# Row maxima of one head over all keys, their turn a unit later, and five smaller moves in an attention and expert kernel

## The chip, the cores and the metric

One Trainium2 chip, all 8 cores, each with its own share of the tokens and no exchange between cores. The metric is the device time of one execution in microseconds, that of the slowest core. Engines are called by the profile's names: PE (TensorE), PEld (its weight loads), DVE (VectorE), ACT (ScalarE), POOL (GpSimd), SP (SyncE, which only issues DMAs here).

## The reference

Attention with 16 heads of 8 columns over 1024 keys, a residual and a layer norm, then 8 experts with the two best taken for each token, a residual and a layer norm.

```python
x = layernorm(x + attn(x, w_qkv, w_out))     # x: (4, 1024, 128), float32
x = layernorm(x + ffn(x, router_w, w13, w2))
# attn: softmax(q @ k.T / sqrt(8)) @ v, then @ w_out
# ffn: top 2 of 8 experts, silu(gate) * up, I = 256
```

## The kernel before

Each core takes 512 tokens of one batch row, in 2 groups of 256, and all 1024 keys. A group is 2 tiles of 128 tokens. Heads go in pairs: 8 pairs and 2 groups make 16 pair-groups, called `pg`. A pair-group has four units, numbered through as n from 0 to 63 (so unit 4p is the first of pair-group p).

**Layout.** Q and K stand with one head in a strip of 32 rows of the array: 8 columns, each split in a high and a low part, in three products, and a fourth row for each that carries the shift (the row maximum, subtracted inside the product so that the exponential can't overflow). `QX` and `KX` hold them; their rows are filled by DMAs from `q_parts` and `k_parts` (`lay_q`, `lay_k`). Of pair-group 0 they are made in place. A pair of heads takes strips 0 and 1, or 2 and 3 (`slot_of`), and the pair two ahead has the other two.

**Three chains run side by side over the units.**
- Maxima, 8 units ahead (AHEAD): `score_max(m)` on PE multiplies a tile of 128 tokens with half the keys, 512, for both heads: two products, one per head and PSUM bank. DVE (`find_max`) reduces both banks in one instruction of 1024 elements to two maxima. After four units `join_max` takes the larger of the two halves, `turn_max` transposes the row maxima, and SP brings them into the shift rows of QX with two small DMAs (`load_shift`).
- Scores: `score(n)` on PE makes keys by tokens for both heads, four products of 256 columns. ACT exponentiates each head's bank of 512 columns (`exponentiate_head`). There are three banks for them up to unit 55 (TAIL = 56), so score n+1 waits for the first exponential of n. At the first unit of a pair-group `score` also waits for the shift (`shift_in`).
- Values, 2 units behind (LAG): `times_v(n)` is 16 products of 128 columns that use all 128 rows of the array. ACT copies the finished outputs of a pair-group (`copy_out`) at its unit 4p+1, between the two exponentials.

The maxima have two buffers of two banks; turned outputs (`turn_out`, after units 18, 34 and 50) and the output projection (unit 42) use the same two. From unit 56 on all three double banks serve the scores.

**PE's order** is written out by hand: in iteration n `score(n)`, `score_max(n + 8)`, `times_v(n - 2)`. Products of zeros (`idle_products`, 6 after units 0 and 1, where there are no values yet) keep PE at work. The experts follow as one dense stretch of products on PE.

**Other queues.** ACT also casts the experts' weights to their high part, one expert each at n = 4, 8, ... 32 (`high_weights`); POOL subtracts for the low part (`low_weights`), and earlier makes the low parts of Q and K (`low_part`). SP holds, in this order: the first inputs, two experts, Q's rows, then for each pair-group its shift, and behind the first of them the rows of K's low part and Q's second group, behind the second K's second group.

```python
for head in range(2):                       # score_max, before
    rows = slice((slot + head) * SLOT, (slot + head + 1) * SLOT)
    tokens = QX[rows, at, g * G:(g + 1) * G]...[:, tile]
    last = nc.tensor.matmul(target[:, head * BANK:(head + 1) * BANK], tokens,
                            KX[rows, at, half * BANK:(half + 1) * BANK], ...)
```

Of the kernel before, what the change touches and what calls it, by code (L numbers as in the profile page):

```python
# [22 lines left out]
ALU = mybir.AluOpType  # L23
# [4 lines left out]
P = 128  # L28
# [33 lines left out]
IDLE_STEP = 6  # L62
IDLE_FIRST = 14
# [94 lines left out]
def tail_buffer(n):  # L158

    return (n - TAIL + len(MAX_FILLS)) % MAX_BUFFERS if n < TAIL + MAX_BUFFERS else MAX_BUFFERS if n == TAIL + MAX_BUFFERS else tail_buffer(n - BUFFERS)  # L160
# [13 lines left out]
def post_ln_block(nc, head_rows, xT, xres, w_qkv, w_out, router_t, w13, w2, out):  # L174
    with ExitStack() as ctx:
# [34 lines left out]
        maxima = sb("maxima", [P, 2, 2, 2, GT])  # L210
# [131 lines left out]
        def _(sp):  # L342
# [30 lines left out]
            for pg in range(PGS):  # L373
                load_shift(pg)
                if pg == 0:
                    for t in K_TERMS:
                        if K_PART[t] == 1:
                            lay_k(sp, 0, t)
                    for t in Q_TERMS:
                        lay_q(sp, 1, t)  # L380
# [22 lines left out]
        def _(pool):  # L403
# [20 lines left out]
            def low_weights(e):  # L424
# [15 lines left out]
            for e in range(NX):  # L440
                low_weights(e)
# [8 lines left out]
        def _(pe):  # L450
# [24 lines left out]
            def score_max(m):  # L475
# [12 lines left out]
                target = wide[max_buffer("maxima", m)]  # L488
                for head in range(2):
# [6 lines left out]
            def score(n):  # L496
# [4 lines left out]
                if j == 0:  # L501

                    pe.wait_ge(shift_in, (pg + 1) * 2 * 16)
# [5 lines left out]
                elif n < TAIL + MAX_BUFFERS:  # L509
                    kind, last_fill = MAX_FILLS[n - TAIL - MAX_BUFFERS]  # L510
# [156 lines left out]
            for n in range(-AHEAD, TAIL):  # L667
                if n >= 0:
                    score(n)
                score_max(n + AHEAD)  # L670
                if n + AHEAD in LATE_AT:
                    project_late(LATE_AT.index(n + AHEAD))
                if n == IDLE_FROM:
                    pe.wait_ge(zero_ready, 1)
# [4 lines left out]
                else:  # L679
                    if n == AT_TURN + 1:  # L680
                        times_v(n - LAG - 1)
                    if n >= LAG:
# [41 lines left out]
        def _(act):  # L724
# [35 lines left out]
            def high_weights(e):  # L760
                act.wait_ge(experts_in[e], 2 * 16)
                nc.scalar.copy(w13_hi[:, e, :], w13_in[:, e % WBUF, :]).then_inc(w_high, 1)  # L762

# [32 lines left out]
            for n in range(-AHEAD, ENTRIES):  # L796
# [20 lines left out]
                if n % 4 == 0 and 0 < n // 4 <= NX:  # L817
                    high_weights(n // 4 - 1)
# [26 lines left out]
        def _(dve):  # L845
# [14 lines left out]
            def find_max(m):  # L860
# [3 lines left out]
                nc.vector.tensor_reduce(maxima[:, pg % 2, half, :, tile], wide[max_buffer("maxima", m)][:, :].rearrange("p (h k) -> p h k", h=2),  # L864
                                        AX_X, ALU.max).then_inc(max_done, 1)

            def join_max(pg):

                dve.wait_ge(max_done, (pg + 1) * UNITS)

                need(dve, max_turned, pg - 1)
# [256 lines left out]
```

## Time and profile before

| | |
|---|---|
| median of 3 executions | 152.67 us (152.58 to 153.6) |
| the profiled execution | 153.6 us |
| its spans, slowest and fastest core | 151.5 us (core 3), 148.0 us (core 0) |
| PE busy | 133.9 us (88%) |
| DVE busy | 119.5 us (79%) |
| ACT busy | 98.2 us (65%) |
| POOL busy | 25.6 us (17%) |

The span runs from the first to the last instruction of a core; the device time has a little more around it. A busy PE is not PE at its peak, since its records overlap. The stage from 18 to 97 us holds the 64 units; experts fill the rest to the end. Rows of a timeline give start and length in us; "x2" in them merges neighbours of one kind, and what stands in brackets is idle time before it and what ended it.

### The profile page before, as it was taken

The page shows a single profiled execution, that of the slowest core. Times are in us where ns is not written, and L with a number is a line of the kernel's source. Part 1 is how long each engine was busy: PE and PEld are TensorE (multiplying, and loading weights), DVE is VectorE, ACT ScalarE, POOL GpSimd, SP SyncE. Part 2 cuts the span into 40 slices and gives each one's busy share as a digit, 9 for nine tenths or more (in the row PEclk, how much of TensorE's full clock was granted, in tenths as well). Part 3 has the DMA queues.
Part 4 walks back from the last instruction along what each step waited for, and adds up shares of the span by engine and source line. Part 5 has one row for each costly group of instructions (what it writes and reads, how often), then busy time and mean ns, then how long its engine had stood idle before and what let it go on. Part 6 is the DMA issues. An engine that isn't in the chain of part 4 may idle for free.

```text
span 151.5 us, 4447 instructions; the slowest of 8 cores (148.0 to 151.5 us)
## 1 busy us (share of the span) xinstructions
PE 133.9 (88%) x1822; PEld 96.7 (64%) x1822; DVE 119.5 (79%) x239; ACT 98.2 (65%) x186; POOL 25.6 (17%) x35
## 2 busy tenths in 40 slices
PE   7889989898889888889799999898999999999950
PEld 5223646454556555555565655586899999999950
DVE  5179966999999999999999999943178786466872
ACT  3445435999998999998889868979643671322100
POOL 7916300203321330330000100010010100001001
PEclk9999955999999999999999999999999999999996
DMA  4581549074153300000000000000000000000000
GB/s 91 148 160 52 123 111 187 4 209 107 23 176 108 100 9 0 5 1 5 0 5 3 4 1 5 0 5 4 0 0 2 4 0 0 0 4 0 35 2 35
DMA packets 6211, 6.54 MB, mean 43 GB/s; under 512 B 1648, under 2 KB 4208, under 8 KB 6192
## 3 DMA queue, kind: packets, MB, share of 16 engines
q1 hardware_dynamic: 5408, 5.87, 15.5%
q10 hardware_dynamic: 784, 0.40, 1.3%
q8 instruction: 14, 0.23, 0.6%
q14 instruction: 5, 0.04, 0.1%
HBM read 4.20 MB, written 0.26 MB: 29 GB/s over the span
## 4 chain that ended last, share of the span: by engine, by line
PE 44%; ACT 19%; issue 14%; DVE 13%; DMA 6%; POOL 1%; POOLq 0%; DVEq 0%; ACTq 0%
ACT probs L765 14%; DVE maxima L864 9%; PE psO L536 7%; PE wide L518 6%; PE psO L663 5%; PE wide L621 5%; PE wide L492 4%; PE wide L622 4%; PE wide L623 4%; PE psM L518 2%; DMA xT_sb<-xT 2%; DMA w_qk_sb<-w_qkv 2%; PE psO L454 2%; DMA KX<-k_parts 2%; ACT w_hi L762 2%
## 5 line engine op out<-in xcount | busy, mean ns | idle before, releaser
L864 DVE TENSOR_REDUCE maxima<-wide 128x2 f32<-128x1024 f32 x64 | 75.4, 1209 | 4.0 <-PE wide L492 3.5
L765 ACT ACTIVATE probs<-wide 128x512 f32<-128x512 f32 x74 | 42.9, 603 | 8.5 <-PE psM L518 5.1
L536 PE MATMUL psO<-probs,VX 128*32 128x128 f32 x1024 | 40.6, 280 | 0.8 <-ACT oT_sb L774 0.5
L518 PE MATMUL wide<-QX,KX 32*128 32x256 f32 x180 | 32.0, 331 | 5.2 <-ACT probs L765 3.2
L492 PE MATMUL wide<-KX,QX 32*128 32x512 f32 x128 | 33.0, 515 | 1.5 <-DMA KX<-k_parts 0.7
L536 PEld LDWEIGHTS psO<-probs,VX 128*32 128x32 f32 x1024 | 24.6, 110 | 10.9 <-ACT probs L765 4.3
L518 PEld LDWEIGHTS wide<-QX,KX 32*128 32x128 f32 x180 | 19.4, 188 | 15.4 <-ACT probs L765 10.1
L765 ACT ACTIVATE probs<-psM 128x512 f32<-128x512 f32 x38 | 22.9, 602 | 3.0 <-PE wide L518 2.7
L518 PE MATMUL psM<-QX,KX 32*128 32x256 f32 x76 | 19.4, 335 | 2.7 <-ACT probs L765 2.0
L833 ACT ACTIVATE silu_sb<-wide 128x512 f32<-128x512 f32 x16 | 9.6, 599 | 18.7 <-PE wide L623 18.5
L621 PE MATMUL wide<-x1T_hi,w_hi 128*128 128x256 f32 x64 | 19.7, 307 | 0.0
L622 PE MATMUL wide<-x1T_lo,w_hi 128*128 128x256 f32 x64 | 18.0, 282 | 0.0
L623 PE MATMUL wide<-x1T_hi,w_lo 128*128 128x256 f32 x64 | 18.0, 282 | 0.0
L426 POOL TENSOR_TENSOR w_lo<-w_in,w_hi 128x512 fp32r<-128x512 f32 x8 | 10.2, 1274 | 40.1 <-ACT w_hi L762 40.1
L518 PEld LDWEIGHTS psM<-QX,KX 32*128 32x128 f32 x76 | 11.5, 189 | 7.6 <-ACT probs L765 5.9
L492 PEld LDWEIGHTS wide<-KX,QX 32*128 32x128 f32 x128 | 12.6, 195 | 5.8 <-DVE maxima L864 2.5
L1027 DVE TENSOR_TENSOR hT<-wide,silu_sb 128x512 f32<-128x512 f32 x16 | 10.8, 688 | 6.3 <-ACT silu_sb L833 5.0
L432 POOL TENSOR_TENSOR var<-moment,minus_half 128x2 f32<-128x2 f32 x4 | 2.8, 695 | 58.1 <-DVE moment L919 58.1
L621 PEld LDWEIGHTS wide<-x1T_hi,w_hi 128*128 128x128 f32 x64 | 12.2, 190 | 0.6 <-issue 0.6
L663 PE MATMUL psO<-w_sb,hT 128*128 128x128 f32 x92 | 12.2, 275 | 0.0
L622 PEld LDWEIGHTS wide<-x1T_lo,w_hi 128*128 128x128 f32 x64 | 12.2, 191 | 0.0
L623 PEld LDWEIGHTS wide<-x1T_hi,w_lo 128*128 128x128 f32 x64 | 12.1, 190 | 0.0
(120 smaller groups left out, 138.0 us busy)
## 6 DMA issues: line engine op xcount, KB each, us to landing
w_in<-w SPq DMA_DIRECT2D x8, 256.0 KB, 3.1
w_sb<-w SPq DMA_DIRECT2D x8, 128.0 KB, 3.3
KX<-k_parts SPq DMA_DIRECT2D x3, 256.0 KB, 3.7
xT_sb<-xT SPq DMA_DIRECT2D x2, 256.0 KB, 3.3
QX<-turned_max SPq DMA_DIRECT2D x32, 1.0 KB
QX<-q_parts SPq DMA_DIRECT2D x3, 128.0 KB, 2.5
KX<-k_parts ACTq DMA_DIRECT2D x2, 128.0 KB, 2.5
xres_sb<-xres SPq DMA_DIRECT2D x1, 256.0 KB, 2.8
```

The source lines that it names most:

```text
L426: nc.gpsimd.tensor_tensor(w13_lo[:, e, :], w13_in[:, e % WBUF, :], w13_hi[:, e, :].bitcast(F32), ALU.subtract).then_inc(w_split, 1)
L492: last = nc.tensor.matmul(target[:, head * BANK:(head + 1) * BANK], tokens, KX[rows, at, half * BANK:(half + 1) * BANK], start=True, stop= ...
L518: last = nc.tensor.matmul(score_bank(n, head)[:, k * G:(k + 1) * G], KX[rows, at, keys], QX[rows, at, g * G:(g + 1) * G], start=True, stop ...
L536: last = nc.tensor.matmul(psO[at:at + VCOLS, pg % 2 * P:(pg % 2 + 1) * P], VX[:, j * KT + k, 2 * pair + head, :], probs[:, n % PBUF, head ...
L621: nc.tensor.matmul(target, high, high_t, start=True, stop=False)
L622: nc.tensor.matmul(target, high, low_t, start=False, stop=False)
L623: return nc.tensor.matmul(target, low, high_t, start=False, stop=True)
L663: last = nc.tensor.matmul(y_bank(f, t), hT[:, f % HBUF, blk, t * P:(t + 1) * P], w2_sb[:, e, blk, :], start=(blk == 0), stop=(blk == BLOCK ...
L765: nc.scalar.activation(probs[:, n % PBUF, head * KT:(head + 1) * KT].rearrange("p h t -> p (h t)"), score_bank(n, head), ACT.Exp, scale=SC ...
L833: nc.scalar.activation(silu_sb[:, f % SILUS].rearrange("p b t -> p (b t)"), psB[f % BUFFERS][:, 0:BANK], ACT.Silu).then_inc(silu_done, 1)
L864: nc.vector.tensor_reduce(maxima[:, pg % 2, half, :, tile], wide[max_buffer("maxima", m)][:, :].rearrange("p (h k) -> p h k", h=2), AX_X, ...
L1027: nc.vector.tensor_tensor(hT[:, f % HBUF], psB[f % BUFFERS][:, BANK:2 * BANK].rearrange("p (b t) -> p b t", b=BLOCKS), silu_sb[:, f % SILU ...
```

## The change

- For pair-groups from 1 on, `score_max` takes one head and all 1024 keys: `half` is now the head, and both products have the same 32 rows and the same tokens. `find_max` reduces 1024 elements to one maximum, straight into `row_max`. The joins go, except that of pair-group 0, which is as before.
- `turn_max(p)` is issued on DVE after the first maxima unit of the next pair-group (m = 4p + 4), not after the last of its own.
- `score` no longer waits for the shift at the first unit of a pair-group (0 and those from TAIL on still do). PE waits for it in the iteration before, n = 4p - 1, ahead of `times_v`.
- The rows of K's low part of the first group are sent by ACT's queue, behind the read of the fourth late projection, not by SP's behind the first shift.
- Five products of zeros ahead of score 0 and five behind it.
- POOL casts the experts' weights itself, ahead of its subtraction; ACT's casts go.
- In the tail, the third double bank (`wide[2]`) is used by score 57 and waits for the exponentials of unit 55 only; the late maxima buffer goes to score 58.

```diff
 def tail_buffer(n):
-    return (n - TAIL + len(MAX_FILLS)) % MAX_BUFFERS if n < TAIL + MAX_BUFFERS else ...
+    early, late = (max_buffer(*fill) for fill in MAX_FILLS[-MAX_BUFFERS:])
+    return (early, MAX_BUFFERS, late)[(n - TAIL) % BUFFERS]
...
                 if pg == 0:
-                    for t in K_TERMS:
-                        if K_PART[t] == 1:
-                            lay_k(sp, 0, t)
                     for t in Q_TERMS:
                         lay_q(sp, 1, t)
...
-            def low_weights(e):
+            def split_weights(e):
+                pool.wait_ge(experts_in[e], 2 * 16)
+                nc.gpsimd.tensor_copy(w13_hi[:, e, :], w13_in[:, e % WBUF, :]).then_inc(w_high, 1)
                 pool.wait_ge(w_high, e + 1)
...
+                if pg > 0:
+                    head = half
+                    rows = slice((slot + head) * SLOT, (slot + head + 1) * SLOT)
+                    tokens = QX[rows, at, g * G:(g + 1) * G].rearrange("p (i t) -> p t i", t=GT)[:, tile]
+                    for half in range(2):
+                        last = nc.tensor.matmul(target[:, half * BANK:(half + 1) * BANK], tokens,
+                                                KX[rows, at, half * BANK:(half + 1) * BANK], start=True, stop=True)
+                    last.then_inc(keys_scored, 1)
+                    return
...
-                if j == 0:
-
+                if j == 0 and (n == 0 or n >= TAIL):
                     pe.wait_ge(shift_in, (pg + 1) * 2 * 16)
...
-                elif n < TAIL + MAX_BUFFERS:
-                    kind, last_fill = MAX_FILLS[n - TAIL - MAX_BUFFERS]
+                elif n == TAIL + 1:
+                    pe.wait_ge(exp_done, exp_count(TAIL - 1) - (1 if single_of(TAIL - 1, 1) == 0 else 0))
+                elif n < TAIL + BUFFERS:
+                    kind, last_fill = MAX_FILLS[(n - TAIL) // 2 - MAX_BUFFERS]
...
             for n in range(-AHEAD, TAIL):
+                if n == IDLE_FROM:
+                    pe.wait_ge(late_read, 2)
+                    idle_products(IDLE_WAIT, psO[:, 0:G])
                 if n >= 0:
                     score(n)
+                if n == IDLE_FROM:
+                    idle_products(IDLE_WAIT, psO[:, 0:G])
                 score_max(n + AHEAD)
...
-                if n == IDLE_FROM:
-                    pe.wait_ge(zero_ready, 1)
...
+                    if n % PER_PAIR == PER_PAIR - 1 and 0 < n < TAIL - 1:
+                        pe.wait_ge(shift_in, ((n + 1) // PER_PAIR + 1) * 2 * 16)
                     if n >= LAG:
                         times_v(n - LAG)
...
-            def high_weights(e):
-                act.wait_ge(experts_in[e], 2 * 16)
-                nc.scalar.copy(w13_hi[:, e, :], w13_in[:, e % WBUF, :]).then_inc(w_high, 1)
...
-                if n % 4 == 0 and 0 < n // 4 <= NX:
-                    high_weights(n // 4 - 1)
+                if n + AHEAD == LATE_AT[LATE_PARTS]:
+                    for t in K_TERMS:
+                        if K_PART[t] == 1:
+                            lay_k(act, 0, t)
...
+                if pg > 0:
+                    head = half
+                    if v == 0:
+                        need(dve, max_turned, pg - 1)
+                    nc.vector.tensor_reduce(row_max[:, pg % 2, tile, head:head + 1], wide[max_buffer("maxima", m)][:, :],
+                                            AX_X, ALU.max).then_inc(max_done, 1)
+                    return
...
-                    if m % UNITS == UNITS - 1:
-                        join_max(m // UNITS)
-                        turn_max(m // UNITS)
+                        join_first()
+                        turn_max(0)
+                    if m % UNITS == 0 and m > UNITS:
+                        turn_max(m // UNITS - 1)
+                    if m == ENTRIES - 1:
+                        turn_max(PGS - 1)
```

## Rows read from the trace of the kernel before

**Rows 1.** Cores view: core, its span in us, mean granted clock.

```profile
core 3: 151.5 us, clock 0.970
...
core 7: 149.6 us, clock 0.987
```

**Rows 2.** Stages of core 3: busy us by engine, granted clock, DMA.

```profile
22.00:27.00 5.00, 4.81 (x60) 2.78 (x56) 3.17 (x3) 2.94 (x6) 0.00 (x0) 0.58 0.75 157
```

**Rows 3.** Groups, core 3: form, count, busy us, mean ns, idle before.

```profile
L864 DVE TENSOR_REDUCE maxima<-wide 128x2 f32<-128x1024 f32 x64 | 75.4, 1209 | 4.0 <-PE wide L492 3.5
...
L762 ACT CAST w_hi<-w_in 128x512 fp32r<-128x512 f32 x8 | 5.0, 622 | 0.0
...
L872 DVE TENSOR_REDUCE row_max<-maxima 128x4 fp32r<-128x8 f32 x16 | 2.6, 164 | 0.6
```

**Rows 4.** Timeline, core 3: start, us, engine, form; scores 4, 24, 28, 56.

```profile
26.97 0.35 PE L518 MATMUL wide<-QX,KX 32*128 32x256 f32 x1 [0.19 <-ACT probs L765]
...
53.19 0.35 PE L518 MATMUL psM<-QX,KX 32*128 32x256 f32 x1 [0.20 <-ACT probs L765]
...
58.34 0.35 PE L518 MATMUL wide<-QX,KX 32*128 32x256 f32 x1 [0.20 <-ACT probs L765]
...
95.85 0.50 PE L518 MATMUL wide<-QX,KX 32*128 32x256 f32 x4
```

**Rows 5.** Timeline, core 3, no cast: scores 44, 45, 47 and 48.

```profile
79.92 0.38 PE L518 MATMUL wide<-QX,KX 32*128 32x256 f32 x2
...
81.11 0.38 PE L518 MATMUL psM<-QX,KX 32*128 32x256 f32 x1
...
81.55 0.64 PE L536 MATMUL psO<-probs,VX 128*32 128x128 f32 x16
81.65 0.60 ACT L765 ACTIVATE probs<-psM 128x512 f32<-128x512 f32 x1
82.26 0.27 ACT L774 COPY oT_sb<-psO 128x128 f32<-128x128 f32 x1
...
83.57 0.38 PE L518 MATMUL wide<-QX,KX 32*128 32x256 f32 x2
...
84.86 0.35 PE L518 MATMUL psM<-QX,KX 32*128 32x256 f32 x1
```

**Rows 6.** Timeline, core 3: maxima products, two queued together, one alone.

```profile
8.72 0.74 PE L492 MATMUL wide<-KX,QX 32*128 32x512 f32 x4
...
11.15 0.51 PE L492 MATMUL wide<-KX,QX 32*128 32x512 f32 x2 [0.63 <-DVE KX L853]
```

**Rows 7.** Timeline, core 3: values, and the turn behind them.

```profile
66.64 0.65 PE L536 MATMUL psO<-probs,VX 128*32 128x128 f32 x16
...
67.21 0.66 PE L580 MATMUL wide<-ident,oT_sb 128*128 128x128 f32 x4
```

**Rows 8.** Timeline, core 0, TensorE: the first scores.

```profile
17.43 0.38 PE L518 MATMUL psM<-QX,KX 32*128 32x256 f32 x1
...
18.59 0.50 PE L492 MATMUL wide<-KX,QX 32*128 32x512 f32 x2 [0.66 <-DMA KX<-k_parts]
19.02 0.83 PE L454 MATMUL psO<-zero_sb 128*128 128x256 bf16 x6
19.78 0.38 PE L518 MATMUL wide<-QX,KX 32*128 32x256 f32 x1
...
23.46 0.35 PE L518 MATMUL wide<-QX,KX 32*128 32x256 f32 x1 [0.19 <-ACT probs L765]
```

**Rows 9.** Timeline, core 3: score 57.

```profile
96.89 0.50 PE L518 MATMUL wide<-QX,KX 32*128 32x256 f32 x4 [0.54 <-DVE maxima L864]
```

**Rows 10.** Timeline, core 3: first turn, and the score behind it.

```profile
14.80 0.25 DVE L879 STREAM_TRANSPOSE turned_max<-row_max 128x64 f32<-128x64 f32 x1
...
18.20 0.18 PEld L518 LDWEIGHTS psM<-QX,KX 32*128 32x128 f32 x1 [0.29 <-DMA QX<-turned_max]
```

**Rows 11.** DMA issues, core 3: count, size, median us to landing.

```profile
out<-out_sb SPq DMA_DIRECT2D x2, 128.0 KB, 1.7
```

More of the change, by code:

```diff
@@ L62 @@
 IDLE_STEP = 6
+IDLE_WAIT = 5
 IDLE_FIRST = 14
@@ L158, in tail_buffer @@
 def tail_buffer(n):
-    return (n - TAIL + len(MAX_FILLS)) % MAX_BUFFERS if n < TAIL + MAX_BUFFERS else MAX_BUFFERS if n == TAIL + MAX_BUFFERS else tail_buffer(n - BUFFERS)
+    early, late = (max_buffer(*fill) for fill in MAX_FILLS[-MAX_BUFFERS:])
+    return (early, MAX_BUFFERS, late)[(n - TAIL) % BUFFERS]
 def exp_count(n):
@@ L209, in post_ln_block @@
         probs = sb("probs", [P, PBUF, 2 * KT, G])
-        maxima = sb("maxima", [P, 2, 2, 2, GT])
+        maxima = sb("maxima", [P, 2, 2, GT])
         row_max = sb("row_max", [P, 2, GT, SQUARE], F32R)
@@ L440, in _ @@
             for e in range(NX):
-                low_weights(e)
+                split_weights(e)
             root(0)
@@ L863, in find_max, with join_first @@
                 dve.wait_ge(keys_scored, m + 1)
-                nc.vector.tensor_reduce(maxima[:, pg % 2, half, :, tile], wide[max_buffer("maxima", m)][:, :].rearrange("p (h k) -> p h k", h=2),
+                if pg > 0:
[5 more added lines that the diff above has]
+                    return
+                nc.vector.tensor_reduce(maxima[:, half, :, tile], wide[max_buffer("maxima", m)][:, :].rearrange("p (h k) -> p h k", h=2),
                                         AX_X, ALU.max).then_inc(max_done, 1)
-            def join_max(pg):
-                dve.wait_ge(max_done, (pg + 1) * UNITS)
-                need(dve, max_turned, pg - 1)
-                nc.vector.tensor_reduce(row_max[:, pg % 2].rearrange("p t c -> p c t")[:, 0:2], maxima[:, pg % 2].rearrange("p f h t -> p h t f"),
+            def join_first():
+                dve.wait_ge(max_done, UNITS)
+                dve.wait_ge(row_max_cleared, 1)
+                nc.vector.tensor_reduce(row_max[:, 0].rearrange("p t c -> p c t")[:, 0:2], maxima.rearrange("p f h t -> p h t f"),
                                         AX_X, ALU.max).then_inc(row_max_ready, 1)
             def turn_max(pg):
-                dve.wait_ge(row_max_ready, pg + 1)
+                if pg == 0:
+                    dve.wait_ge(row_max_ready, 1)
+                else:
+                    dve.wait_ge(max_done, (pg + 1) * UNITS)
                 need(dve, shift_in, pg * 2 * 16)
@@ L997, in _ @@
                     if m == UNITS - 1:
-                        dve.wait_ge(row_max_cleared, 1)
-                    if m % UNITS == UNITS - 1:
-                        join_max(m // UNITS)
-                        turn_max(m // UNITS)
+                        join_first()
[4 more added lines that the diff above has]
+                        turn_max(PGS - 1)
                 if n in TURN_AT:
```

## The prediction

> **What bounds the kernel now.** I read the cores view first, then the busy time by stage, then the timeline of a few units. The slowest core of the profiled execution, core 3, spans 151.5 us, and its mean clock is the lowest; core 7 takes 149.6 us [rows 1]. The stages say where the difference is: from 22 to 27 us the granted clock of core 3 is 0.58, so most of that stretch ran at 1.2 GHz and not at 2.4 [rows 2]. It fell after TensorE had stood still between the first scores and the maxima product that waits for K's rows. So the base for an undisturbed execution is 149.6, and for this one 151.5. The time measured around it is 153.6, so 2.1 us lie outside the span; the median, 152.67, lies between the two bases plus 2.1 (151.7 and 153.6).
>
> Then the groups. VectorE's 64 reductions take 1209 ns each [rows 3], the largest share of any engine but TensorE, and it looks like the bound. The timeline says otherwise for most pairs. From score 24 to score 28, one pair of heads, 5.15 us pass [rows 4]; four reductions and the join and turn fit in less than that, and TensorE waits for ScalarE at both ends of it. A cast on ScalarE is in that pair. Where there is none, the pair takes 84.86 - 79.92 = 4.94 us [rows 5]. The whole stretch from score 4 to score 56 is 95.85 - 26.97 = 68.9 us [rows 4]: 8 pairs with a cast at 5.15, 5 without at 4.94, and 3.0 us for three turns of outputs, a turn of attention, a projection and the delays behind them.
>
> Inside a unit: the score starts, values follow 0.44 us later (81.55 - 81.11), the first exponential starts at 0.54 (81.65 - 81.11), takes 0.60, and the next score starts 1.19 us after the last (81.11 - 79.92) [rows 5]. TensorE itself would be done sooner: after values, the next product that waits for nobody comes 67.21 - 66.64 = 0.57 us later [rows 7]. So its own floor is 0.44 + 0.57 = 1.01 us a unit, and about 0.18 us a unit is slack. That slack is what the change draws on.
>
> **One head over all keys.** Before, the two products of a maxima unit belong to two heads, which lie in different 32-row strips of the array, and they run side by side. After, for all units from 4 on, both products have the same head, so the same strip, and the second must follow the first. What a second 512-column product in an occupied strip costs is shown at the start of the kernel: two units queued together last 0.74 us, one lasts 0.51 [rows 6], so 0.23 us. No stretch of the trace shows a maxima product beside scores with a strip of its own occupied twice, so the bounds are 0 (it hides beside the score's strips) and 0.23; I take 0.23, since values use all rows and now come 0.44 us after the score, just as long as the maxima pair needs alone (0.51 less the end that overlaps). The floor becomes 1.24 us a unit, which is more than the 1.19 of the loop through ScalarE.
>
> The Trainium skill, TensorEngine Tiling (Array Packing), Key Properties, speaks against this edit: it is different tiles that load weights and multiply in parallel; the 0.23 us of a second pair in strips already taken agree with it [rows 6]. The Trainium skill, TensorE: Matmul & The Clock Gate, section "Wait — 56ns, not 53.3ns?", gives 512 columns about 0.216 us start to start; with that for 0.23 the sum below would end some 0.6 us lower, an estimate.
>
> There is a second effect in unit 4p+1. ScalarE's copy of outputs stands between its two exponentials and waits for values: they start at 81.55, the copy at 82.26, and score 47 at 83.57, 2.46 us after score 45 [rows 5]. Values that start 0.23 later push copy, second exponential, next first exponential and score 47 all by 0.23, to 2.69. So a pair becomes 1.24 + 2.69 + 1.24 = 5.17 us, against 5.15 with a cast and 4.94 without.
>
> **Joins, casts, the wait of the scores.** These are gains on engines that then have time to spare. VectorE loses 15 joins of 0.164 us [rows 3] and ScalarE 8 casts of 0.62. The pair without joins and casts is set by TensorE at 5.17, so they bring nothing by themselves; without their removal the pairs with a cast would be longer still. GpSimd takes the casts into its idle time; bounds for one are 0 and, at worst, delay of the next subtraction, far ahead of the experts. The wait for the shift leaves score 4p: score 48 comes 1.29 us after 47, where 1.19 is usual [rows 5], so 0.10 a pair was paid, and it is already out of my 1.24. It is now ahead of values 4p+1; satisfied, it costs between 0 and 0.05, and I take 0.
>
> Sum of the stretch: 8 x (5.17 - 5.15) + 5 x (5.17 - 4.94) = +1.3. Of the 3.0 us of extras I keep 2.6, since VectorE, now behind in nothing, no longer delays the turn at unit 50. So +0.9.
>
> **Zeros.** Core 0 shows the start undisturbed [rows 8]. Six zeros and their end take 19.78 - 19.02 = 0.76, five thus 0.65. Five stand ahead of score 0, and the maxima product ahead of them is 0.23 longer: score 0 moves from 17.43 to 18.31. Then 0.43 for the score, five zeros more, and the next maxima product starts at 19.39 and not at 18.59, where it waited 0.66 for K's rows; that wait is covered. It takes 0.66 to the zeros and these 0.76: score 1 at 20.81, not 19.78. One unit with zeros, 1.43, and two at 1.24 bring score 4 to 24.7 against 23.46: +1.3 us, and nothing later takes it back, as TensorE stays the bound.
>
> **K's low rows.** One DMA of about 0.5 us leaves SP's queue between the first shift and Q's rows and goes behind a V copy on ScalarE. Behind it there wait the last V copy and the first exponentials, both due later. Bounds: 0, and 0.5 later landing; five zeros cover that. SP's three Q transfers start 0.5 earlier. The second turn now waits for the first product of pair 2, so K's second rows go about 2 us later; they are due at unit 8, some 5 us off.
>
> **The end.** Score 57 waited 0.54 us for the last reduction [rows 9]. It now has a bank that the exponentials free, and the last join is gone: -0.5, with bounds 0 and -0.9.
>
> Sum on an undisturbed slowest core: 149.6 + 1.3 + 0.9 - 0.5 = 151.3; with 2.1 outside, 153.4. Against the profiled execution's own 153.6 this is nothing: the change costs 1.7 and the end of the slow clock, 1.9, is given back. Against the median it is +0.5%.
>
> **Rivals.** (a) *The second half is hidden beside the scores.* For it: scores and maxima of four strips together take no longer than maxima alone. Against: rows 6. Then a pair takes 4.94 - 0.10 = 4.84, the stretch 62.9 + 2.6 = 65.5, so -3.4; the start costs 0.5; the end -0.5: 149.6 - 3.4 + 2.1 = 148.3. Chance 0.18. (b) *The halves follow one another, but the copy of outputs is not pushed*, as values are done earlier than I read: a pair is 4 x 1.24 = 4.96, so 13 x 0.21 = 2.7 less: 150.7. Chance 0.15. (c) *The clock falls all the same*, at the start or elsewhere, on some core: +1 to +2.5 on 153.4, say 155.3. For it: gaps between the early products remain. Chance 0.15. (d) *The shift comes too late.* The turn follows the first reduction of the next pair: the second product ends 0.75 after score 4p-4, the reduction 1.25 later, at 2.0. The wait is met at 1.24 + 2.69 + 0.67 = 4.60. So 2.6 us may pass from turn to landing. The two issues and a quiet landing of 1.7 [rows 11] make about 2.5; the one measured under load is 18.20 - 14.80 = 3.4 [rows 10]. At 3.4 TensorE would stall 0.8 us in each of 13 pairs: 153.4 + 10.4 = 163.8. Chance 0.07. My forecast, 153.4, has 0.45, with a range of its own of 152.2 to 154.8.
>
> **How the numbers follow.** About 1% is what a measurement can tell here from no change, so faster means under 151.1 and slower over 154.2. Faster: all of (a), and 0.08 of (b): 0.26. Slower: (d), 0.13 of (c) and 0.13 of the forecast: 0.33. Within: 0.41. The range takes in the forecast, (b), the upper part of (a) and (c): 148.8 to 155.6; it leaves out (d) and most of (a).
>
> **What would show it.** Right: in the timeline the values of a unit start about 0.67 us after its score and not 0.44; the score of 4p+3 comes 2.7 us after that of 4p+1; VectorE has idle time ahead of most reductions, released by maxima products; score 1 is a microsecond later; no core has a low clock at 20 us. Wrong: values still at 0.44 to 0.5 (a); 2.5 us from 4p+1 to 4p+3 (b); granted clock under 1 in a stage (c); TensorE waiting on the turned maxima's transfer ahead of values (d).

## The result, and the profile of the changed kernel

Twelve executions of the changed kernel have a median of 201.09 us (155.0 to 202.15), against 152.75 us for the kernel before (152.2 to 159.72). This number can't be read without its parts: in three executions all cores kept their clock, and these took 155.0, 155.15 and 155.42 us, 1.0143 times the time before (95% interval 1.0081 to 1.0204). In the other nine, one to three cores have a low mean clock, so they spent long at 1.2 GHz: eight of them took 197.24 to 202.15 us, the profiled one, where one core fell for 6.8 us, 158.42.

| | before | after |
|---|---|---|
| median of 3 executions (after: the three undisturbed ones) | 152.67 | 155.15 |
| span of an undisturbed core | 148 to 149.6 | 151.2 to 152.9 |
| score 4 to score 56 | 68.9 | 71.1 |
| score 56 to score 60 | 5.06 | 4.34 |
| PE busy, slowest core | 133.9 (88%) | 144.0 (92%) |
| ACT busy, slowest core | 98.2 (65%) | 95.1 (61%) |

The cores view of the profiled execution: core, span in us, mean granted clock.

```profile
core 1: 155.9 us, clock 0.974
...
core 6: 152.6 us, clock 0.998
```

Core 1 lost its clock at 11.2 us, 2.1 us after TensorE had waited 2.80 us for an input, and had it back at 18.0, before the first scores. The stages of core 1 (busy us by engine, granted clock, DMA share, GB/s):

```profile
11.00:18.20 7.20, 7.19 (x11) 1.86 (x12) 5.43 (x7) 2.25 (x6) 2.53 (x2) 0.53 0.11 29
18.20:20.00 1.80, 1.80 (x11) 1.35 (x12) 1.18 (x2) 1.02 (x2) 0.63 (x1) 1.00 0.02 3
```

All further readings are of core 6, whose clock is full up to 151.9 us. (Every core of every kernel here ends at 1.2 GHz, for the last 0.2 to 3.8 us of its span. That keeps the mean clock of an undisturbed core under 1, and is not counted as a fall below.) Its groups answer to [rows 3]:

```profile
L882 DVE TENSOR_REDUCE row_max<-wide 128x1 fp32r<-128x1024 f32 x60 | 72.7, 1215 | 6.7 <-PE wide L495 6.1
...
L425 POOL CAST w_hi<-w_in 128x512 fp32r<-128x512 f32 x8 | 4.9, 613 | 24.1 <-DMA w_sb<-w 24.0
...
L885 DVE TENSOR_REDUCE maxima<-wide 128x2 f32<-128x1024 f32 x4 | 4.7, 1215 | 1.6 <-PE wide L502 1.6
```

The reductions take as long as they did (1215 ns), only four still write to `maxima`, and VectorE now idles 6.7 us ahead of the 60 others, 6.1 of it for the maxima products. The bound has moved to TensorE, as forecast: VectorE waits for it here, and ScalarE does in the next rows. The timeline of units 5 to 7 answers to [rows 5] (start, length in us):

```profile
27.67 0.38 PE L529 MATMUL wide<-QX,KX 32*128 32x256 f32 x2
27.68 0.50 PE L495 MATMUL wide<-KX,QX 32*128 32x512 f32 x1
...
28.02 0.39 PE L495 MATMUL wide<-KX,QX 32*128 32x512 f32 x1
...
28.35 0.65 PE L547 MATMUL psO<-probs,VX 128*32 128x128 f32 x16
...
28.92 0.38 PE L529 MATMUL psM<-QX,KX 32*128 32x256 f32 x1
...
29.06 0.27 ACT L786 COPY oT_sb<-psO 128x128 f32<-128x128 f32 x1 [0.25 <-PE psO L547]
...
30.36 0.38 PE L529 MATMUL wide<-QX,KX 32*128 32x256 f32 x1
```

The two maxima products of a unit are no longer merged in one row: the second starts 0.34 us after the first and ends at 28.41, 0.73 after the first began, where two in different strips took 0.51 [rows 6]. Values follow 28.35 - 27.67 = 0.68 us behind the score, not 0.44 [rows 5]. ScalarE's copy waits 0.25 us for them, and score 7 comes 30.36 - 27.67 = 2.69 us after score 5. A plain unit is 1.25 us and a pair 5.20, with a cast of weights in it or not. The start answers to [rows 8] and [rows 10]:

```profile
15.26 0.25 DVE L902 STREAM_TRANSPOSE turned_max<-row_max 128x64 f32<-128x64 f32 x1
...
19.31 0.72 PE L455 MATMUL psO<-zero_sb 128*128 128x256 bf16 x5
...
19.96 0.38 PE L529 MATMUL psM<-QX,KX 32*128 32x256 f32 x1
...
20.39 0.72 PE L455 MATMUL psO<-zero_sb 128*128 128x256 bf16 x5
...
22.47 0.38 PE L529 MATMUL wide<-QX,KX 32*128 32x256 f32 x1
...
26.42 0.38 PE L529 MATMUL wide<-QX,KX 32*128 32x256 f32 x1
```

From the turn to score 4 pass 11.16 us. Two more places matter: unit 11, where TensorE stands still for a shift, and the tail, which answers to [rows 9] and has no wait left:

```profile
35.93 0.39 PE L495 MATMUL wide<-KX,QX 32*128 32x512 f32 x1
...
36.72 0.65 PE L547 MATMUL psO<-probs,VX 128*32 128x128 f32 x16 [0.40 <-DMA QX<-turned_max]
...
97.54 0.74 PE L529 MATMUL wide<-QX,KX 32*128 32x256 f32 x8
```

### The profile page after: what moved, and what is told of

The parts are those of the page before. It is cut to its first block, busy times and chain, and to the rows that moved or that the text cites. A ratio compares the mean times of both kernels' runs of the same rounds, so it can differ in the third digit from the quotient of the medians.

```text
span 155.9 us, 4452 instructions; the slowest of 8 cores (151.3 to 155.9 us)
## 1 busy us (share of the span) xinstructions
PE 144.0 (92%) x1832; PEld 97.8 (63%) x1832; DVE 118.0 (76%) x224; ACT 95.1 (61%) x178; POOL 30.3 (19%) x43
## 4 chain that ended last, share of the span: by engine, by line
PE 72%; issue 11%; DMA 7%; ACT 5%; DVE 2%; POOLq 0%; POOL 0%; SPq 0%; DVEq 0%; ACTq 0%
PE psO L547 19%; PE wide L495 12%; PE wide L529 7%; PE psO L674 5%; ACT probs L777 5%; PE wide L632 4%; PE wide L634 4%; PE wide L633 4%; PE psM L529 3%; DMA xT_sb<-xT 3%; DMA w_qk_sb<-w_qkv 2%; PE psO L455 2%; DMA QX<-turned_max 2%; PE wide L502 1%; PE wide L573 1%
## 5 line engine op out<-in xcount | busy, mean ns | idle before, releaser
L882 DVE TENSOR_REDUCE row_max<-wide 128x1 fp32r<-128x1024 f32 x60 | 72.7, 1215 | 7.7 <-PE wide L495 7.1
L495 PE MATMUL wide<-KX,QX 32*128 32x512 f32 x120 | 43.8, 445 | 0.0
L529 PE MATMUL wide<-QX,KX 32*128 32x256 f32 x180 | 30.9, 323 | 0.7
L529 PEld LDWEIGHTS wide<-QX,KX 32*128 32x128 f32 x180 | 18.6, 183 | 9.0 <-ACT probs L777 6.9
L495 PEld LDWEIGHTS wide<-KX,QX 32*128 32x128 f32 x120 | 18.6, 191 | 2.0 <-DVE maxima L885 1.5
L529 PE MATMUL psM<-QX,KX 32*128 32x256 f32 x76 | 18.9, 327 | 0.6 <-ACT probs L777 0.3
L674 PEld LDWEIGHTS psO<-w_sb,hT 128*128 128x128 f32 x92 | 11.3, 191 | 0.1
```

The costliest lines, as they stand in the source:

```text
L495: last = nc.tensor.matmul(target[:, half * BANK:(half + 1) * BANK], tokens, KX[rows, at, half * BANK:(half + 1) * BANK], start=True, stop= ...
L529: last = nc.tensor.matmul(score_bank(n, head)[:, k * G:(k + 1) * G], KX[rows, at, keys], QX[rows, at, g * G:(g + 1) * G], start=True, stop ...
L674: last = nc.tensor.matmul(y_bank(f, t), hT[:, f % HBUF, blk, t * P:(t + 1) * P], w2_sb[:, e, blk, :], start=(blk == 0), stop=(blk == BLOCK ...
L882: nc.vector.tensor_reduce(row_max[:, pg % 2, tile, head:head + 1], wide[max_buffer("maxima", m)][:, :], AX_X, ALU.max).then_inc(max_done, 1)
```

## The experiments

Twelve kernels, on three chips: the first four on one, the next six on another, the last two on a third. Each ratio is to the kernel before on the same chip. "Undisturbed" means a core that did not fall to 1.2 GHz before its end.

**Two heads again.** The changed kernel with only the maxima products, their reductions and the joins put back.

```diff
-                if pg > 0:
-                    head = half
...
-                    for half in range(2):
-                        last = nc.tensor.matmul(target[:, half * BANK:(half + 1) * BANK], tokens, ...
-                    return
                 for head in range(2):
```

> The changed kernel, with only the product of the maxima put back: two heads side by side over half the keys, with the joins; turns, casts, zeros, K's rows and tail stay changed. Theory (the second product in an occupied strip is the loss): values start 0.44 us after their score again, a pair of heads takes 4.85 to 5.0 us and not 5.20, scores 4 to 56 take 66 to 68 us and not 71.2; time about 151.5, within 1% of before. Rival (zeros and the later shift are the loss): 154.5 to 155.5, as the changed kernel.

152.57 us (151.1 to 157.48, 10 executions), ratio 0.9997 [0.9947, 1.0048]. On core 5, undisturbed, a pair takes 4.86 us and the stretch from score 4 to 56 67.6, against 71.1: this edit alone costs 3.5 us. And in nine of ten executions no core has a mean clock under 0.957. In the tenth the four cores of one die have 0.871 to 0.944 and spans up to 155.3 us; by the mean, the lowest was at 1.2 GHz for 2 x (1 - 0.871) x 155.3 = 40 us, in one fall or in several. In the profiled execution cores lose the clock behind stalls and get it back. Core 6, timeline of TensorE at unit 11 and its stages:

```profile
35.35 0.67 PE L538 MATMUL psO<-probs,VX 128*32 128x128 f32 x16 [1.80 <-DMA QX<-turned_max]
...
36.68 1.08 PE L538 MATMUL psO<-probs,VX 128*32 128x128 f32 x16
```

```profile
35.00:40.00 5.00, 4.61 (x70) 2.95 (x74) 2.68 (x5) 2.16 (x5) 3.24 (x4) 0.66 0.10 27
40.00:60.00 20.00, 18.11 (x356) 11.29 (x356) 19.49 (x26) 17.99 (x37) 5.65 (x6) 1.00 0.27 78
```

After a stall of 1.80 us the next values take 1.08 instead of 0.65; the clock falls at 35.8 and is back 3.4 us later. The same happens on core 7 at unit 11 and on four cores at unit 47, for 3.4 or 6.8 us. But all eight cores stand still at both places, for 0.6 to 1.8 and 0.9 to 1.2 us, and ten of these sixteen stalls have no fall behind them, one of 1.16 us among them. The length of a stall alone does not decide.

**One head alone.** The kernel before with only the products, reductions and joins of the change.

```diff
+                if pg > 0:
+                    head = half
...
+                    for half in range(2):
+                        last = nc.tensor.matmul(target[:, half * BANK:(half + 1) * BANK], tokens, ...
+                    return
                 for head in range(2):
```

> The kernel before with one part of the change alone: products of one head over all keys, reduced straight into the row maxima, no joins but the first. Theory: values 0.67 us after the score; every pair takes about 5.2 us, with or without a cast; scores 4 to 56 take 71 us and not 68.9, the start loses 0.7; time 155 to 156, 1.5 to 2% slower than before. Rival (the second product is hidden and something else slowed the changed kernel): 152 to 153.

208.16 us (206.01 to 210.67, 6 executions), ratio 1.350 [1.338, 1.362], with a low core in every execution. Undisturbed cores of the profiled one span 150.6 to 151.5 us (with 2.5 outside about 154, a little under the 155 to 156 expected), and a pair takes 5.23 with a cast of ScalarE in it as without. In each execution one to three cores are far longer. The cores view, and the stages of core 1:

```profile
core 1: 208.4 us, clock 0.656
core 2: 151.2 us, clock 0.992
```

```profile
15.00:20.00 5.00, 4.43 (x29) 3.13 (x28) 4.50 (x6) 2.56 (x6) 1.94 (x2) 1.00 0.48 120
20.00:60.00 40.00, 40.00 (x378) 20.32 (x378) 23.67 (x24) 21.93 (x44) 5.07 (x4) 0.51 0.31 84
60.00:100.00 40.00, 40.00 (x396) 20.80 (x398) 23.39 (x26) 22.32 (x45) 5.08 (x4) 0.50 0.04 11
100.00:147.00 47.00, 47.00 (x466) 24.75 (x460) 28.14 (x35) 23.32 (x47) 0.70 (x1) 0.50 0.01 2
147.00:163.00 16.00, 16.00 (x189) 12.19 (x188) 4.06 (x26) 10.01 (x13) 0.72 (x1) 0.50 0.01 2
163.00:200.00 37.00, 36.95 (x323) 36.37 (x323) 24.34 (x81) 13.59 (x23) 2.12 (x3) 0.99 0.01 5
```

The clock falls at the first scores, at 20.5 us, 0.7 us behind a stall of 0.57, and comes back at 163.9, in the experts. All this time the records show TensorE busy for 40.00 of 40.00 us. A unit takes 2.17 us there. So the edit of the maxima products by itself makes both losses: 1.25 us a unit where the clock is full, and a core that stays at 1.2 GHz once it is there.

**No zeros.** The changed kernel with `IDLE_WAIT = 0`.

```diff
-IDLE_WAIT = 5
+IDLE_WAIT = 0
```

> The changed kernel without the ten products of zeros around the first score. Theory: they lie on the path, 1.1 to 1.3 us: from the turn of the first maxima to score 4 takes about 10 us and not 11.2; time 153.8 to 154.1. Rival (they keep the clock up and pay for themselves): a core's granted clock falls at about 20 us again, and the time is no lower than the changed kernel's.

208.05 us (205.68 to 211.47, 6 executions). Undisturbed cores span 150.1 to 152.0, about 1 us less than with the zeros, and need 10.1 to 10.3 us from the first turn to score 4, not 11.16. So the zeros cost 0.9 to 1.0 us, and the theory is right about the path. But two to five cores of every execution stay low, so the time follows the rival. In the profiled one core 6 falls at 21.8 us until 151.5; cores 1 and 7 fell at 21.0 and 20.3 and were back after 3.4 us, so the loop of one head does get its clock back at times. Core 4 falls at 35.54, at the end of a stall of 0.80 us at unit 11, and stays low until 151.6:

```profile
core 4: 197.6 us, clock 0.702
```

```profile
35.45 1.05 PE L547 MATMUL psO<-probs,VX 128*32 128x128 f32 x16 [0.80 <-DMA QX<-turned_max]
```

The zeros thus seem to spare falls at the first scores.

**One product.** The changed kernel without the second product of each maxima unit; half of the keys are not looked at for them.

```diff
-                    for half in range(2):
-                        last = nc.tensor.matmul(target[:, half * BANK:(half + 1) * BANK], tokens, ...
+                    last = nc.tensor.matmul(target[:, 0:BANK], tokens, KX[rows, at, 0:BANK], start=True, stop=True)
```

> The changed kernel with the second of the two maxima products left out from pair-group 1 on (half of the keys is not looked at, so row maxima are partly of old scores); the reductions keep their size. It prices the product by itself. Theory: the unit falls from 1.25 to 1.19 us, where the loop through ScalarE bounds it, a pair from 5.20 to 4.85, scores 4 to 56 from 71.2 to 66, time 149 to 150. Rival (the copy of outputs or VectorE set the pace): 5.1 or more a pair, 154 us.

179.92 us (176.04 to 181.2, 4 executions), where 149 to 150 was expected. At full clock a unit takes 1.19 us and a pair 4.84, as expected: the second product is what takes a unit to 1.25. The time is that of the clock. But all eight cores of the profiled execution lose the clock, all first around unit 11 or unit 47, for 6.8 to 99 us. Units 11 and 47 take 1.89 and 2.30 us on core 0: TensorE is faster again and stands still longer for the shift. So a single product a unit, with nothing queued behind it in its strip, does not protect the clock either.

**Full-array zeros in every unit.** The changed kernel with three products of zeros on all 128 rows, 256 columns each, ahead of each maxima product from pair-group 2 on. They are useless work, written to the bank that the maxima product then overwrites.

```diff
+                if pg > 1:
+                    idle_products(3, target[:, 0:G])
```

> The changed kernel with three more products of zeros over all rows and columns of the array (128x128, 256 columns) ahead of each maxima product from pair-group 2 on. It is slower on purpose, 0.6 us more in each of 56 units at full clock. Theory (the clock stays low because single strips are little work for the array, not because TensorE waits): a core whose clock falls gets it back within some 10 us and all cores have a mean clock over 0.95; time 180 to 195. Rival (it has nothing to do with the amount of work): cores stay at 1.2 GHz to the experts, 240 us or more.

198.69 us (198.44 to 199.22, 4 executions), above the 180 to 195 expected, since a unit takes 2.10 us and not 1.85. What counts is the clock, in the cores view:

```profile
core 0: 195.0 us, clock 0.994
...
core 6: 195.4 us, clock 0.991
```

No core lost it, in any of the four executions (the lowest mean is 0.991). The theory of too little array work wanted that, but the run does not separate it from the stalls: with units of 2.10 us the shift is never late, unit 11 takes 2.10 like the others, and so the stall is gone too. No core fell here, so nothing is shown of how a fallen core would have fared.

**Casts alone.** The kernel before with the casts of the experts' weights on GpSimd.

```diff
             def low_weights(e):
+                pool.wait_ge(experts_in[e], 2 * 16)
+                nc.gpsimd.tensor_copy(w13_hi[:, e, :], w13_in[:, e % WBUF, :]).then_inc(w_high, 1)
                 pool.wait_ge(w_high, e + 1)
...
-                if n % 4 == 0 and 0 < n // 4 <= NX:
-                    high_weights(n // 4 - 1)
```

> The kernel before with one part alone: the experts' casts on GpSimd. Theory: with two heads side by side ScalarE's loop set the pace of the 8 pairs with a cast, so they fall from 5.15 to 4.95 to 5.0 us, where VectorE bounds them with join and turn; scores 4 to 56 take 67.4 to 67.9 and not 68.9; 0.6 to 0.9% faster. Rival (VectorE set the pace all along): no change.

151.66 us (150.32 to 153.61, 10 executions), ratio 0.9939 [0.9898, 0.998]. Pairs with a cast go from 5.15 to 4.94 us, the stretch from 68.9 to 67.8. In the changed kernel, where TensorE sets a pair at 5.20, it has nothing to shorten.

**Two heads, and no stalls at units 11 and 47.** "Two heads again" with two more edits: the loads of experts 2 to 7 are spread, one behind each shift, and the turns of pairs 3 and 12 stand where they stood before the change.

```diff
+EARLY_TURNS = (0, 3, 12)
...
-                if pg == 2:
-                    for e in range(2, WBUF):
-                        load_expert(e)
+                if 2 <= pg < WBUF:
+                    load_expert(pg)
...
-                if 3 <= pg < 3 + NX - WBUF:
-                    e = WBUF + pg - 3
+                if WBUF <= pg < NX:
+                    e = pg
...
+                    if m % UNITS == UNITS - 1 and m // UNITS in EARLY_TURNS:
+                        turn_max(m // UNITS)
```

> Two heads side by side, as in e1, and the two stalls that e1's trace shows ahead of values taken away: experts 2 and 3 are loaded behind different shifts and not both behind shift 2, so that shift 3 doesn't queue behind them (unit 11 took 1.98 to 2.91 us), and turns 3 and 12 are made at their own pair-group's last unit (unit 47 took 2.34). Theory: units 11 and 47 fall to 1.2 to 1.4, scores 4 to 56 from 67.5 to about 65.8, and with TensorE never standing still there the clock doesn't fall at 35 and 82 us; time 149.5 to 150.5, 1.5 to 2% faster than before. Rival (the stalls move elsewhere): as e1, 151.5 to 152.5.

149.31 us (149.2 to 149.53, 6 executions), ratio 0.9814 [0.9771, 0.9858]: faster than both kernels, and the range of its executions is 0.3 us wide. The cores view, fastest and slowest:

```profile
core 1: 145.4 us, clock 0.996
...
core 3: 147.1 us, clock 0.997
```

Units 11 and 47 take 1.19 and 1.26 us, and no clock falls. But the rival held in part: on some cores a smaller stall appears at unit 19, which takes 1.42 to 2.24 us, and the stretch is 66.7 to 67.4 us and not 65.8. On core 3:

```profile
44.95 0.65 PE L538 MATMUL psO<-probs,VX 128*32 128x128 f32 x16 [0.69 <-DMA QX<-turned_max]
```

**The same without zeros.**

```diff
-IDLE_WAIT = 5
+IDLE_WAIT = 0
```

> e5 without the ten products of zeros around the first score. Theory A: their 1.0 us come back and a fallen clock costs 1 to 2.5 us on some core, as before the change: time the same as e5 within 0.5%. Theory B: the clock's fall at 20 us is rare and cheap with two heads: 0.7% faster than e5.

152.42 us (150.9 to 154.53, 12 executions), ratio 0.9977 [0.9923, 1.003]. Undisturbed cores span 146.1 to 146.6, but four cores of the profiled execution lose the clock, for 3.4 to 10.2 us: three of them at 19.3 to 20.3 us, and core 5 at 44.8, behind a stall of 1.2 us at unit 19. Core 3:

```profile
15.00:19.30 4.30, 3.51 (x26) 2.47 (x25) 4.26 (x5) 2.00 (x5) 3.93 (x5) 1.00 0.63 172
19.30:29.50 10.20, 10.20 (x96) 6.01 (x100) 6.71 (x9) 4.87 (x11) 0.99 (x1) 0.50 0.39 84
29.50:60.00 30.50, 27.71 (x548) 17.02 (x548) 29.96 (x39) 27.47 (x55) 9.98 (x11) 1.00 0.32 91
```

From the first turn to score 4 undisturbed cores need 9.4 to 9.6 us, with the zeros 9.9. So here the ten zeros cost 0.4 us, and with them the time is 3.1 us shorter: neither expectation held, the falls cost more than was thought.

**One head, and no stalls.** The changed kernel with the same two edits, the other loads included (the turn of pair 0 is where it was in it, so only those of pairs 3 and 12 move).

```diff
+EARLY_TURNS = (0, 3, 12)
...
-                if pg == 2:
-                    for e in range(2, WBUF):
-                        load_expert(e)
+                if 2 <= pg < WBUF:
+                    load_expert(pg)
```

> The changed kernel, whole, with two stalls of TensorE taken out: experts 2 to 7 are loaded one behind each shift from the second on, instead of two behind one, and the turns of products 0, 3 and 12 come a unit earlier, as before. Theory A: the clock falls only after a stall of TensorE inside the loop (at the shift of unit 11, and at the turn ahead of the first scores), and the one-head loop cannot get it back once it is gone. Then, as in the two-head kernel with the same edits, no core falls in most executions: 11 us for unit 11 goes back to 1.24, the stretch from score 4 to score 56 is 71.2 - 0.5 - 0.2 = 70.5, spans 150.5 to 151.5, time 153 to 154, in nearly every execution. Theory B: the one-head loop loses the clock by itself, whatever stalls there are; then most executions show one or more cores at 1.2 GHz for a good part of the loop and the time is 180 to 210. The range between (a few executions with a stuck core) means that the stalls left between the first scores are enough.

154.5 us (154.38 to 154.74, 4 executions), ratio 1.0152 [1.0084, 1.022]; all 32 spans lie between 150.6 and 151.8. (The "11 us" of the expectation is a slip: unit 11 took 1.5 to 1.9 us in the changed kernel.) Every unit 11 takes 1.25 us, on core 6:

```profile
35.31 0.39 PE L495 MATMUL wide<-KX,QX 32*128 32x512 f32 x1
35.63 0.64 PE L547 MATMUL psO<-probs,VX 128*32 128x128 f32 x16
36.21 0.38 PE L529 MATMUL psM<-QX,KX 32*128 32x256 f32 x1
```

The stretch from score 4 to 56 is 70.7 us: 13 x 5.20 and 3.1 of extras. The price of one head without falls is thus 154.5 - 149.3 = 5.2 us against the same kernel with two: 3.9 in this stretch and 1.3 ahead of score 4.

**The wait in front of the score.** The fastest kernel with the wait for K's shift back ahead of score 4p.

```diff
-                if j == 0 and (n == 0 or n >= TAIL):
+                if j == 0:
...
-                    if n % PER_PAIR == PER_PAIR - 1 and 0 < n < TAIL - 1:
-                        pe.wait_ge(shift_in, ((n + 1) // PER_PAIR + 1) * 2 * 16)
```

> The fastest kernel so far (two heads a product, both stalls out) with one edit: the wait for K's shift stands again ahead of the score of unit 4p, where it was before the change, and not ahead of the values of unit 4p+1. Theory: a wait in front of a score costs what the trace of before shows there, a score 1.29 instead of 1.19 after the last one, so 0.08 to 0.10 in each of 13 pairs: pair 4.94 instead of 4.86, stretch from score 4 to score 56 1.0 to 1.3 us longer (67.0 to 68.1), time 150.3 to 150.6. Rival: the 0.08 a pair came from the turn's place or from VectorE, and the wait is free where it is satisfied; then the stretch and the time are unchanged, 149.3.

149.24 us (149.05 to 149.77, 6 executions), ratio 0.9814 [0.9764, 0.9864]: no change. Yet the theory is right about a plain pair: score 4p comes 1.28 us after its forerunner, and the pair takes 4.94 and not 4.85. The sum is unchanged, 66.8 us where the fastest kernel has 66.7 to 67.4. With the wait in its later place small delays are gone that other pairs have in the fastest kernel (4.9 to 5.0 us instead of 4.85), and unit 19 takes 1.31 to 1.33 us on all cores, not 1.42 to 2.24. The effects cancel.

**The two halves of "no stalls", one head.** First only the spread loads, then only the early turns of pairs 3 and 12, on one chip. Against "One head, and no stalls" the first is:

```diff
-EARLY_TURNS = (0, 3, 12)
+EARLY_TURNS = (0,)
```

> The changed kernel with the first half alone of what kept its clock: experts 2 to 7 are loaded one behind each shift from the second on; the turns stay where the change put them. Theory A: the two loads behind one shift make the shift of pair 3 late, TensorE stands still at unit 11, and that is where cores lose the clock; spreading them shortens unit 11 from 1.71 to 1.25 or nearly, and 0 of 4 executions show a low core: 154.4 to 154.8. Theory B: it needs the earlier turn of pair 3 as well, since one load still stands ahead of its shift; then unit 11 stays above 1.4 and most executions are at 197 to 202. Theory C: neither; the stretch of executions seen for the kernel without stalls was luck, and both halves show some executions at 200.

154.72 us (154.64 to 155.21, 4 executions), ratio 1.0134 [1.0061, 1.0208]; no core low. Unit 11 takes 1.54 to 1.78 us, where the profiled execution of the changed kernel has 1.52 to 1.86: the stall is a little smaller on most cores and still 0.45 us on two. So it is not gone, as theory B has it, and yet no execution fell. Core 6:

```profile
35.63 0.64 PE L547 MATMUL psO<-probs,VX 128*32 128x128 f32 x16 [0.26 <-DMA QX<-turned_max]
```

And the second:

```diff
-                if 2 <= pg < WBUF:
-                    load_expert(pg)
+                if pg == 2:
+                    for e in range(2, WBUF):
+                        load_expert(e)
```

> The changed kernel with the second half alone: the turns of pairs 3 and 12 are issued behind the last maxima unit of their own pair, one unit earlier, as before the change; the experts are loaded as in the changed kernel, two behind the third shift. The turn is issued 1.25 us earlier than in the changed kernel, and TensorE waited there 0.82 us (0.46 of it lengthened the unit). Theory A: the stall of unit 11 is the place where cores lose the clock; 1.25 us is more than the 0.82, so unit 11 takes 1.25 and no execution shows a low core: 154.4 to 154.8. Theory B: the transfers of the experts' rows, not the turn, set the landing; unit 11 stays at 1.6 to 1.7, and most executions are at 197 to 202.

155.12 us (154.9 to 199.41, 4 executions). Unit 11 takes 1.25 us on every core of the profile, so theory A is right about the stall; but one execution of the four has core 7 at 196.9 us with a mean clock of 0.71. So this stall is hardly the only door to the low clock. With two loads behind one shift the clock is lost in 9 of 12 executions (8 with a core low for most of the units) and 1 of 4; with the loads spread in none of 8. On the one chip that both last kernels shared this is 1 of 4 against 0 of 4, which tells nothing by itself.

## Why the prediction was right or wrong

The undisturbed executions (155.15 us) lie inside the range of 148.8 to 155.6, 1.8 us above the forecast of 153.4; the median over all, 201.09, lies far outside. That 155.15 is inside is in part luck: it is above the forecast's own range of 152.2 to 154.8, and the room up to 155.6 was there for rival (c), while here several terms, each 0.4 to 0.5 too low, filled it. By its steps:

- **What bounds the kernel.** Shown: the price of a pair went to TensorE's, and VectorE and ScalarE wait for it.
- **One head over all keys.** The mechanism was as written. The second product costs 0.73 - 0.51 = 0.22 us, now seen beside scores, and "One product" gives it back. A unit is 1.25 (forecast 1.24), 4p+1 to 4p+3 2.69 (2.69), a pair 5.20 (5.17). The 0.03 a pair make 0.4 us. Rivals (a) and (b) are out. The Trainium skill's rule that it is different tiles that run in parallel (TensorEngine Tiling (Array Packing), Key Properties) agrees with these rows.
- **Joins, casts, the wait.** Casts on GpSimd bring 5.15 to 4.94 a pair where TensorE has slack ("Casts alone"). That they bring nothing beside the new products was nearly so: "One head alone", without the other moves, has a stretch of 71.35 us, and "One head, and no stalls", with all of them, 70.66. That "0.10 a pair was paid" for the wait is right for a plain pair (4.94 against 4.85 with two heads) and wrong for the sum, as stalls elsewhere took it back.
- **Extras of 3.0 us, of which "I keep 2.6".** Wrong: they are 3.05 (70.66 - 13 x 5.20 without stalls). The wait at unit 50 did go, 3.85 to 3.31 us for two units, but units with turns and the projection now run beside TensorE's longer loop and grew by as much. +0.5.
- **The shift.** Rival (d) wanted a stall in each of 13 pairs; it came in one, unit 11, whose shift is issued behind two experts' loads: +0.46. The stretch adds up: 69.8 + 0.4 + 0.5 + 0.5 = 71.2, for 71.1 measured.
- **Zeros: +1.3.** Mis-sized. Turn to score 4 is 11.16 us here; before, on core 0, the turn came at 14.09 and score 4 at 23.46 [rows 8], so 9.37: +1.8. Score 0 comes 4.70 after the turn, 3.34 before: 1.36 of the 1.8 are ahead of score 0, where 0.88 was forecast. By "No zeros" 0.9 to 1.0 of the 1.8 are the zeros; the rest came with the longer maxima products and the other moves at the start. Between the scores it is nearly as worked out: score 1 comes 2.51 us after score 0 (2.50 forecast).
- **The end: -0.5.** Score 56 to 60 takes 4.34 us for 5.06: -0.7, inside its bounds.
- **Around the span.** 155.15 - 152.7 = 2.5 us lie outside in the undisturbed executions, where 2.1 was taken from the one of before: +0.4. With this the terms give 153.4 + 1.4 + 0.5 - 0.2 + 0.4 = 155.5, 0.3 more than measured.
- **The clock, rival (c).** This is the step that failed. It took a fall to cost "+1 to +2.5", the size that core 3 showed in the kernel before [rows 1, 2], where the clock comes back after 6.8 us. Already the profiled execution, with a fall ahead of the loop, is 3.3 us over the undisturbed ones. Inside the loop the price was wrong by its kind: eight of twelve executions have cores 27 to 48 us longer. The forecast changed TensorE's work and kept the old price for a fall.

How long did a core stay low? For a core at mean clock 0.705 and span 199.5 us, the low time is 2 x (1 - 0.705) x 199.5 = 118 us. The nearest core with a trace is core 4 of "No zeros": mean clock 0.702, span 197.6, low from 35.5 us (unit 11) to 151.6, and again for its last 1.6 us, 118 in all. So a core with these means probably fell at unit 11 too and stayed low up to the experts. Nine of the fourteen long cores of the changed kernel have a mean clock of 0.703 to 0.706. That is an inference from means: no trace of these executions exists.

**Shown and not shown.** Shown: the one-head products are the cause of both costs (put back, both go; alone, both come; all on one chip), and the cost at full clock is the strip used twice. In the traces every one of the 31 falls has a stall of TensorE of 0.5 to 2.8 us just before it: the clock falls between 0.1 us before the end of the stall and 2.3 us after it. Most such stalls have no fall behind them, and the kernel before, where TensorE stands still for 0.40 us in each pair with a cast, does not fall at these on any core. The fourteen falls in kernels with two heads last 3.4 to 10.2 us. Of the five in the units of kernels with one head two last 3.4 us, and three last 116 to 143, up to the experts.

Not shown: why the loop of one head often does not get the clock back while the records show TensorE busy all the time. That two products one after another in a strip are less work for the array than two side by side, and that this decides, is a conjecture. "One product", with less work still, speaks against it: in five of its eleven falls the clock came back inside the stage of units, after 6.8 to 51 us. "Full-array zeros in every unit" can't support it, as it had no stall and no fall. Nor is it shown that the stall of unit 11 makes the long executions. With the stalls taken out or made smaller and the loads spread, 8 of 8 executions are undisturbed, but "turns only" has no stall there and one long execution of four. And the changed kernel was not run again on the chips of the last experiments, so a difference between chips in how readily the clock falls is a rival that nothing here excludes.

## What to carry to other kernels

Two small products that share a row strip run one behind the other, at 0.22 us for 512 columns here; merge work on VectorE (a join of 0.16 us for four units) only if it doesn't move that to the engine that then bounds. When an edit changes what TensorE does in a long loop, price a fall of its clock anew: the loss of a fall is small only as long as the loop gets the clock back. Take out stalls even where they cost little by themselves: two of them, 0.8 and 1.1 us longer than a plain unit on core 5 (1.98 and 2.34 us for units that else take 1.2), made with the falls on other cores the difference between a ratio of 0.9997 and one of 0.9814. Then look where the next stall is: here it had moved to unit 19.

## What the hardware showed unexpectedly

- One core alone stayed at 1.2 GHz for 143 us (20.5 to 163.9) with TensorE busy in every microsecond of the record, while the other seven ran the same stage at 2.4 GHz. A unit took 2.17 us there and 1.25 at 2.4 GHz. The Trainium skill, TensorE: Matmul & The Clock Gate, section "What's actually happening", describes the low state as the default that activity releases. The traced falls of the kernels with two heads agree, where it was back after 3.4 to 10.2 us; here a busy record was not enough.
- With half of the maxima products left out all eight cores lost the clock: the faster TensorE stood still longer at units 11 and 47 (0.6 to 2.1 us and about 1.0, where the changed kernel has up to 0.54 and none).
- The one traced fall at unit 11 with one head came at the end of a stall of 0.80 us and lasted 116 us; the same place in the profiled execution of the changed kernel has stalls of up to 0.54 us and no fall.
- GpSimd casts 128x512 to fp32r in 613 ns, as fast as ScalarE's 622 [rows 3].
